# Running the four value-matmul blocks of a head group together in one slot instead of spreading them over four

## The chip, the cores and the metric

The kernel runs on one core of a Trainium2 chip. A core has five engines that run their own instruction streams and meet through semaphores: TensorE (PE, with its weight loads shown apart as PEld), VectorE (DVE), ScalarE (ACT), GpSimd (POOL) and SyncE (SP), which here only issues DMAs. The metric is the device time of the program in microseconds (us), lower is better.

## The reference

Eight sequences of 512 tokens and 128 channels go through one adaptive-layernorm block: causal attention with 16 heads of width 16, then a small gated feed-forward part.

```
x: (8, 512, 128)      mod = (silu(c) @ wmod) -> sa, ca, ga, sb, cb, gb per batch
h = layernorm(x) * (1 + ca) + sa
q, k, v = h @ Wq, h @ Wk, h @ Wv            # each (512, 256), 16 heads of 16
scores  = q k^T / sqrt(8), causal mask
out     = softmax(scores) @ v               # per head
x = x + ga * (out @ Wo)
h = layernorm(x) * (1 + cb) + sb
x = x + gb * sigmoid(xr @ W_r^T) * (relu(xk @ W_k^T)^2 @ W_v^T)
```

Here xr and xk mix each token of h with the token before it. The change touches only where the product softmax(scores) @ v stands in TensorE's instruction order.

## The kernel before

**Iterations, groups, slots.** The program is a software pipeline written out by hand. `body(t)` runs for t = -1 to 9, with t = 2 to 5 as a hardware loop of four passes. Each body has four groups g = 0 to 3 (four heads each), and each group has 12 slots, three for each head. Groups that have first-pass work are numbered through below as 4t + g, so there are 32 of them, of which the fourth and later also hold value matmuls.

**What a slot does on TensorE.** `p2_unit` (line 421) writes transposed scores S^T of the group two places back into one of two PSUM banks `st`. `p1_unit` (line 444) writes scores of the present group into one of three PSUM banks `sq`. The three slots of a head have 512, 384 and 128+256 columns. Both are bf16. ACT takes each `st` unit by an exponential into `probs` (line 580), DVE takes each `sq` unit by a masked row maximum (line 775).

**Credits.** With two `st` banks, the p2 unit of slot n waits until ACT has finished the exponential of slot n-2 (semaphore `exp_done`). With three `sq` banks, the p1 unit of slot n waits until DVE has finished the maximum of slot n-3 (`max_done`). Within a slot p2 is issued first, then p1, and TensorE takes its instructions in the order written.

**Value matmuls.** `pv_block(t, tv, g, kb)` (line 459) multiplies the exponentials of the group three places back by the values, for key block kb = 0 to 3, with 512, 384, 256 and 128 columns. The operands are fp32. It is four matmuls, one for each head, whose outputs go to four different 32-partition parts of the bank `po`, so they use four different 32-column parts of the array; each becomes two MATMUL rows in the trace, so a block is 8 rows. All four blocks accumulate into `po`. Block 3 signals `po_ready`; ACT then copies `po` to `out_t` (line 597) after the exponential of slot 11, and TensorE transposes that in the unit `OT` (line 476), in slot 1 or 2 of the next group. GpSimd zeroes the masked part of each key block first (line 939, semaphore `masked`).

**Other units.** Everything else on TensorE (normalized input transposes HT and H2T, projections Q, K, V, output projection WO, feed-forward units KT, R, KV, and MT, the transpose of the row maxima) is placed by the table `SPARE` at a (group, slot), after the p1 unit of that slot and before any value block there. ACT reads such a unit one slot later. In group 0, ACT thus writes `h2T` (line 629) after the exponential of slot 7, and `shift_tmp` (line 606) after those of slots 8 and 9. In group 1, ACT writes the second bf16 part of Q (`mid_part`, line 675) after the exponential of slot 7, and it needs DVE's `rest` (line 816). In group 2 the second half of Q is handled in the same way, after slot 8. In group 3 the unit WO (line 516, 16 MATMUL rows) stands in slot 8 and needs ACT's copy of the unit OB1 (line 670).

**From one group to the next.** p2 of a group needs three small DMAs `q_stack<-shift_T` (line 330) that carry the row maxima: unit MT at slot 5 or 6 on TensorE, copied by ACT (line 637), then issued by SP. SP issues in its own order. In groups 2 and 3 it also writes the projections to DRAM (`stacks_dram<-parts`, line 346), and reads them back as stacks (line 318); the read for the next iteration's group 0 waits until the write of group 2 has landed, and in group 3 the three small DMAs are issued behind that read.

Of the kernel before, what the change touches and what calls it, by code (L numbers as in the profile page):

```python
# [61 lines left out]
UNIT_AT = {**TURNS, **SPARE}  # L62


PV_SLOT = 7
COPY_SLOT = 11
MAXES_SLOT = 2
MASKS_FIRST = (1, 0, 1, 1)
# [16 lines left out]
def build(nc, x, cond_mod, qk_weights, weights, out):  # L85
# [3 lines left out]
    TT = N // P  # L89
# [9 lines left out]
    with ExitStack() as ctx:  # L99
# [132 lines left out]
        def works(b):  # L232
            return 0 <= b < B
# [5 lines left out]
        def left(t, db, n):  # L239

            return UNITS * (t + db - taken(t)) + n

        def group_at(g, lag):

            return (g - lag) // STEPS, (g - lag) % STEPS

        def spare_at(g, slot, t):
            return [u for u in UNIT_AT if UNIT_AT[u][:2] == (g, slot) and works(t + UNIT_AT[u][2])]
# [142 lines left out]
        def _(pe):  # L391
# [8 lines left out]
            def gate_units():  # L400

                pe.wait_ge(s_gate_T, 1)
                for n, bank in enumerate(gate_bank):
                    for i in range(4):
                        last = nc.tensor.matmul(bank[:, i * C:(i + 1) * C], lhsT=gate_wide[:, 4 * n + i, :],
                                                rhs=ident_f[:, :], start=True, stop=True)
                    last.then_inc(s_gate_units, 1)

            def p2_unit(t, tv, g, slot):
                db, pg = group_at(g, 2)  # L410
                if not works(t + db):
                    return
                h, j = divmod(slot, 3)
                if slot == 0:
                    pe.wait_ge(shift_loaded[pg], 48 * (tv + db + 1))
                unit = SLOTS * pg + slot
                if UNITS * (t + db) + unit >= ST:
                    pe.wait_ge(exp_done, left(t, db, unit - ST + 1))
                ps = st_bank[slot % ST]
                for kb, at in (((0, 0),), ((1, 0),), ((2, 0), (3, 2 * P)))[j]:  # L420
                    last = nc.tensor.matmul(ps[:, at:at + N - kb * P],  # L421
                                            lhsT=k_stack[0:SHIFTED, pg, h, kb * P:(kb + 1) * P],
                                            rhs=q_stack[0:SHIFTED, pg, h, kb * P:N], start=True, stop=True)
                last.then_inc(st_ready, 1)

            def p1_unit(t, tv, g, slot):
                if not works(t):
                    return
                h, j = divmod(slot, 3)
                if t == 0 and g == 0 and slot == 0:  # L430
                    pe.wait_ge(s_gates, len(gate_bank))
                    pe.wait_ge(read["K1"], 1)
                    pe.wait_ge(s_first_stack[0], 16 * 2 * len(Q_PARTS))
                elif slot == 0:
                    pe.wait_ge(stacked[g], 16 * 2 * (tv + 1))
                unit = SLOTS * g + slot
                if UNITS * t + unit >= SQ:
                    pe.wait_ge(max_done, left(t, 0, unit - SQ + 1))
                ps = sq_bank[slot % SQ]
                for qb, at in P1_BLOCKS[j]:  # L440
                    end = at + (qb + 1) * P
                    if slot == SLOTS - 1 and qb and works(t + group_at(g, 2)[0]):
                        last.then_inc(stack_used, 1)
                    last = nc.tensor.matmul(ps[:, at:end], lhsT=q_stack[0:STACK, g, h, qb * P:(qb + 1) * P],  # L444
                                            rhs=k_stack[0:STACK, g, h, 0:(qb + 1) * P], start=True, stop=True)
                last.then_inc(sq_ready, 1)

            def pv_block(t, tv, g, kb):

                db, pg = group_at(g, 3)  # L450
                if not works(t + db):
                    return
                if kb == 0:
                    if works(t - 1):
                        pe.wait_ge(read[f"OT{g}"], tv)
                    pe.wait_ge(read["V1" if pg >= 2 else "V0"], tv + db + 1)
                pe.wait_ge(masked, TT * (STEPS * (tv + db) + pg) + kb + 1)
                for h in range(GH):
                    last = nc.tensor.matmul(po_bank[h * VW:(h + 1) * VW, kb * P:N],  # L459
                                            lhsT=v_ones[:, kb, pg * GH + h, :],  # L460
                                            rhs=probs[:, pg % 2, h, KB[kb]:KB[kb + 1]],
                                            start=kb == 0, stop=kb == TT - 1)
                if kb == TT - 1:
                    last.then_inc(po_ready, 1)
# [71 lines left out]
            def body(t, tv):  # L536
                for g in range(STEPS):
                    for slot in range(SLOTS):
                        p2_unit(t, tv, g, slot)
                        p1_unit(t, tv, g, slot)  # L540
                        if slot == ST - 1:
                            db, pg = group_at(g, 3)
                            if works(t + db):
                                if (works(t + group_at(g, 2)[0])) is False:
                                    pe.wait_ge(exp_done, left(t, db, SLOTS * (pg + 1)))
                                pe.sem_inc(exps_seen, 1)  # L546
                        if slot == MAXES_SLOT:
                            db, pg = group_at(g, 1)
                            if works(t + db):
                                if not works(t) or MAXES_SLOT < SQ - 1:  # L550
                                    pe.wait_ge(max_done, left(t, db, SLOTS * (pg + 1)))
                                pe.sem_inc(maxes_seen, 1)  # L552
                        for u in spare_at(g, slot, t):
                            spare_unit(u, t, tv)
                        if t == FIRST and (g, slot) == SPARE["K1"][:2]:
                            gate_units()
                        if PV_SLOT <= slot < PV_SLOT + TT:
                            pv_block(t, tv, g, slot - PV_SLOT)
                if t == LOOP_FIRST:
                    pe.sem_inc(exp_done, -UNITS)  # L560
                    pe.sem_inc(max_done, -UNITS)

            iterations(pe, body)


# [471 lines left out]
```

## Time and profile before

| | |
|---|---|
| median of 3 runs | 466.09 us |
| lowest and highest | 465.03 and 466.39 us |
| span of the profiled execution | 461.9 us |
| PE busy | 395.9 us (86%) |
| DVE busy | 343.3 us (74%) |
| ACT busy | 292.0 us (63%) |
| POOL busy | 206.9 us (45%) |
| value matmuls (line 459) | 1024 rows, 96.9 us busy |
| mean granted TensorE clock | 0.947 |

The profile is of one execution; its span runs from its first to its last instruction. Of the profiled execution no other time than the span is listed, and the median of the runs is 4.2 us above that span. A row's start and length overlap with those of its neighbours, since matmuls are pipelined: how long TensorE needs for a piece of work is read here from one row's start to the next row's start. In a timeline, "idle before" and a releaser stand in brackets where the engine waited.

### The profile page before, as it was taken

Reading aid. Unit: us, or ns where it says so; the run is one execution under the profiler, and the core shown is the slowest. Engines: PE = TensorE matmul, PEld = TensorE weight load, DVE = VectorE, ACT = ScalarE, POOL = GpSimd, SP = SyncE. Lnnn points to the kernel's source line nnn. Section 1 sums busy time; section 2 is a strip of 40 time slices with the busy share of each in tenths; the row PEclk is TensorE's granted clock in tenths of the full one; section 3 lists DMA queues with packets and bytes.
Section 4 is the critical chain, followed back from the end, with each engine's and each line's share of the span. In section 5 each row is a group of like instructions: output and inputs, shape, how many; then the busy total and the mean of one; then the engine's idle time right before and its main releaser. Section 6 shows DMA issues by size and latency. Waiting matters only on the chain. (4 is left out here: it accounts for less than half of the span.)

```text
span 461.9 us, 9637 instructions
## 1 busy us (share of the span) xinstructions
PE 395.9 (86%) x2844; PEld 200.2 (43%) x2844; DVE 343.3 (74%) x1360; ACT 292.0 (63%) x606; POOL 206.9 (45%) x395
## 2 busy tenths in 40 slices
PE   2656786999899998999899989998999899989735
PEld 2332422344444554455445544545454445443323
DVE  5667585688898879887988888888888698851122
ACT  1240382677587768776787768785878486757311
POOL 6341243255455545455544644564555335425310
PEclk9985597999999999999999999999999999998985
DMA  3135345235532373327422662256325632100000
GB/s 120 40 103 182 131 139 202 99 104 179 197 116 99 123 243 139 102 94 240 180 92 92 205 221 99 92 180 227 103 82 170 220 106 80 56 3 25 23 1 23
DMA packets 48727, 56.95 MB, mean 123 GB/s; under 512 B 5688, under 2 KB 42552, under 8 KB 48696
## 3 DMA queue, kind: packets, MB, share of 16 engines
q1 hardware_dynamic: 48696, 56.58, 36.4%
q8 instruction: 14, 0.23, 0.2%
q14 instruction: 17, 0.14, 0.1%
HBM read 28.91 MB, written 25.69 MB: 118 GB/s over the span
## 5 line engine op out<-in xcount | busy, mean ns | idle before, releaser
L775 DVE CUSTOM_DVE_ANT_0 sq<-sq,causal 128x512 f32<-128x512 f32 (+3 forms) x512 | 241.2, 512 | 57.4 <-PE sq L444 55.2
L580 ACT ACTIVATE probs<-st 128x384 f32<-128x384 f32 (+1 forms) x384 | 197.3, 530 | 97.7 <-PE st L421 94.5
L421 PE MATMUL st<-q_stack,k_stack 99*128 99x512 bf16 (+3 forms) x512 | 136.8, 309 | 24.4 <-DMA q_stack<-shift_T 13.9
L444 PE MATMUL sq<-k_stack,q_stack 96*128 96x512 bf16 (+3 forms) x512 | 136.6, 311 | 9.7 <-DMA k_stack<-parts 3.7
L421 PEld LDWEIGHTS st<-q_stack,k_stack 99*128 99x128 bf16 x512 | 42.6, 98 | 127.4 <-ACT probs L580 81.1
L459 PE MATMUL po<-probs,v_ones 128*32 128x512 f32 (+3 forms) x1024 | 96.9, 453 | 0.9 <-POOL probs L939 0.9
L939 POOL TENSOR_SCALAR_AFFINE_SELECT probs<-probs 128x512 f32<-128x512 f32 x128 | 77.8, 635 | 44.3 <-PEq L546 44.3
L775 DVE DVE_READ_ACCUMULATOR2_ANT max_row<- 128x1 f32 x512 | 73.3, 143 | 0.0
L444 PEld LDWEIGHTS sq<-k_stack,q_stack 96*128 96x128 bf16 x512 | 45.6, 100 | 35.4 <-DVE max_row L775 14.5
L954 POOL TENSOR_TENSOR parts<-rest,parts 128x512 bf16<-128x512 f32 x32 | 37.0, 1157 | 39.7 <-ACT parts L675 39.7
L918 POOL TENSOR_SCALAR shift<-max_row 128x16 bf16<-128x16 f32 x32 | 8.3, 259 | 67.8 <-PEq L552 67.3
L459 PEld LDWEIGHTS po<-probs,v_ones 128*32 128x32 f32 x1024 | 20.6, 108 | 39.5 <-issue 34.6
L495 PE MATMUL spare<-hT,w_qk 128*128 128x512 f32 x60 | 33.5, 641 | 1.0 <-ACT hT L629 1.0
L816 DVE TENSOR_TENSOR rest<-spare,parts 128x512 f32<-128x512 f32 x30 | 20.7, 690 | 13.4 <-ACT parts L649 13.4
L947 POOL TENSOR_SCALAR var_eps<-mean_var 128x4 f32<-128x4 f32 x16 | 3.7, 229 | 58.7 <-DVE mean_var L720 58.7
L649 ACT CAST parts<-spare 128x512 bf16<-128x512 f32 x30 | 17.5, 583 | 15.7 <-PE spare L495 14.9
L675 ACT CAST parts<-rest 128x512 bf16<-128x512 f32 x32 | 19.7, 614 | 5.2 <-DVE rest L816 5.1
L482 PE MATMUL spare<-ident_f,x_norm 128*128 128x128 f32 x64 | 11.4, 306 | 12.4 <-DVE x_norm L727 12.4
L597 ACT COPY out_t<-po 128x512 f32<-128x512 f32 x32 | 18.6, 580 | 4.1 <-PE po L459 4.1
L476 PE MATMUL po<-ident_f,out_t 128*128 128x128 f32 x128 | 19.4, 274 | 0.9 <-ACT out_t L597 0.8
L727 DVE TENSOR_SCALAR x_norm<-x_in,mean_var,rstd 128x128 f32<-128x128 f32 x32 | 17.3, 820 | 3.1 <-POOL rstd L948 3.1
L503 PEld LDWEIGHTS spare<-w_rest,hT_v 128*128 128x128 f32 x128 | 18.3, 209 | 2.0 <-issue 0.4
(90 smaller groups left out, 411.8 us busy)
## 6 DMA issues: line engine op xcount, KB each, us to landing
stacks_dram<-parts SPq DMA_DIRECT2D x30, 384.0 KB, 3.2
q_stack<-stacks_dram SPq DMA_DIRECT2D x30, 384.0 KB
k_stack<-stacks_dram SPq DMA_DIRECT2D x30, 384.0 KB
stacks_dram<-parts SPq DMA_DIRECT2D x30, 256.0 KB, 3.5
stacks_dram<-parts SPq DMA_DIRECT2D x30, 128.0 KB, 3.6
x_in<-in_x_dram SPq DMA_DIRECT2D x8, 256.0 KB, 2.8
x_res<-in_x_dram SPq DMA_DIRECT2D x8, 256.0 KB, 2.7
out_dram<-y SPq DMA_DIRECT2D x8, 256.0 KB, 2.7
```

The lines of the kernel that those rows point to most:

```text
L421: last = nc.tensor.matmul(ps[:, at:at + N - kb * P], lhsT=k_stack[0:SHIFTED, pg, h, kb * P:(kb + 1) * P], rhs=q_stack[0:SHIFTED, pg, h, kb ...
L444: last = nc.tensor.matmul(ps[:, at:end], lhsT=q_stack[0:STACK, g, h, qb * P:(qb + 1) * P], rhs=k_stack[0:STACK, g, h, 0:(qb + 1) * P], sta ...
L459: last = nc.tensor.matmul(po_bank[h * VW:(h + 1) * VW, kb * P:N], lhsT=v_ones[:, kb, pg * GH + h, :], rhs=probs[:, pg % 2, h, KB[kb]:KB[kb ...
L476: last = nc.tensor.transpose(ps[:, i * P:(i + 1) * P], out_t[:, i * P:(i + 1) * P], ident_f[:, :])
L495: last = nc.tensor.matmul(ps[:, :], lhsT=w_qk[:, i, half * P:(half + 1) * P], rhs=hT[:, :], start=True, stop=True)
L580: nc.scalar.activation(probs[:, pg % 2, h, lo:hi], st_bank[slot % ST][:, 0:hi - lo], ACT.Exp, scale=SCALE).then_inc(exp_done, 1)
L597: nc.scalar.copy(out_t[:, :], po_bank[:, :]).then_inc(out_t_ready, 1)
L675: nc.scalar.copy(parts[:, i, half, 1, :], rest[:, i, :]).then_inc(mid_done[u], 1)
L775: last = nc.vector.tensor_tensor_reduce(out=row, in0=row, in1=causal[:, N - (qb + 1) * P:N], scale=1.0, scalar=LOWEST, op0=ALU.add, op1=AL ...
L816: nc.vector.tensor_tensor(rest[:, i, :], ps[:, :], parts[:, i, half, 0, :], ALU.subtract).then_inc(read[u], 1)
L939: nc.gpsimd.affine_select(out=d, in_=d, compare_op=ALU.is_ge, fill=0.0, base=0, pattern=[[0, GH], [1, P]], channel_multiplier=-1).then_inc ...
L954: nc.gpsimd.tensor_tensor(parts[:, i, half, 2, :], rest[:, i, :], parts[:, i, half, 1, :], ALU.subtract).then_inc(lo_done[u], 1)
```

## The change

The constant `PV_SLOT` is replaced by a table that says which key blocks run at which slot. Before, block kb ran at slot 7 + kb. Now all four run at slot 10, behind that slot's p2 and p1 units. No instruction is added or removed, no wait is changed, and the other engines' streams are the same.

```diff
-PV_SLOT = 7
+PV_AT = {10: (0, 1, 2, 3)}
...
-                        if PV_SLOT <= slot < PV_SLOT + TT:
-                            pv_block(t, tv, g, slot - PV_SLOT)
+                        for kb in PV_AT.get(slot, ()):
+                            pv_block(t, tv, g, kb)
```

On TensorE in group 1 of the loop, from slot 7 to the first rows of slot 11, before (st0 and st1 are the two banks of p2, sq0 to sq2 the three of p1):

```order
L421 MATMUL st1<-q_stack,k_stack 128x384
L444 MATMUL sq1<-k_stack,q_stack 128x384
L457 ISA
L459 MATMUL po<-probs,v_ones 32x512 x4
L421 MATMUL st0<-q_stack,k_stack 128x256
L421 MATMUL st0<-q_stack,k_stack 128x128
L444 MATMUL sq2<-k_stack,q_stack 128x128
L444 MATMUL sq2<-k_stack,q_stack 128x256
L457 REGISTER_ALU
L459 MATMUL po<-probs,v_ones 32x384 x4
```

The same place in the changed kernel, up to the first of the value blocks:

```order
L421 MATMUL st1<-q_stack,k_stack 128x384
L444 MATMUL sq1<-k_stack,q_stack 128x384
L421 MATMUL st0<-q_stack,k_stack 128x256
L421 MATMUL st0<-q_stack,k_stack 128x128
L444 MATMUL sq2<-k_stack,q_stack 128x128
L444 MATMUL sq2<-k_stack,q_stack 128x256
L421 MATMUL st1<-q_stack,k_stack 128x512
L444 MATMUL sq0<-k_stack,q_stack 128x512
L421 MATMUL st0<-q_stack,k_stack 128x384
L444 MATMUL sq1<-k_stack,q_stack 128x384
L457 ISA
L459 MATMUL po<-probs,v_ones 32x512 x4
```

Four slots of score units (8 to 10 behind 7) now follow each other with nothing between them. Behind them, before slot 11, come the four value blocks:

```order
L459 MATMUL po<-probs,v_ones 32x512 x4
L457 REGISTER_ALU
L459 MATMUL po<-probs,v_ones 32x384 x4
L457 REGISTER_ALU
L459 MATMUL po<-probs,v_ones 32x256 x4
L457 REGISTER_ALU
L459 MATMUL po<-probs,v_ones 32x128 x4
L421 MATMUL st1<-q_stack,k_stack 128x256
L421 MATMUL st1<-q_stack,k_stack 128x128
```

In the changed kernel no score unit stands between the value blocks, and slot 11 follows the last of them.

## Rows read from the trace of the kernel before

**Rows 1.** The page, part 1: busy us (share of span), instructions.
```profile
PE 395.9 (86%) x2844; PEld 200.2 (43%) x2844; DVE 343.3 (74%) x1360; ACT 292.0 (63%) x606; POOL 206.9 (45%) x395
```
**Rows 2.** Windows of one loop pass; busy us per engine, granted clock, DMA share, GB/s.
```profile
222.27:250.28 28.01, 27.63 (x206) 14.94 (x206) 25.07 (x104) 22.61 (x47) 15.62 (x34) 1.00 0.32 107
250.28:269.95 19.67, 18.17 (x145) 8.37 (x144) 15.64 (x69) 13.24 (x29) 9.40 (x15) 1.00 0.62 209
```
**Rows 3.** Timeline of PE, group 2's MT and the next group 0 (start, length, row).
```profile
250.28 0.24 PE L487 MATMUL spare<-ident_b,shift 128*48 128x128 bf16 x1
...
269.96 0.39 PE L421 MATMUL st<-q_stack,k_stack 99*128 99x512 bf16 x1 [1.13 <-DMA q_stack<-shift_T]
```
**Rows 4.** Timeline of SP between the two.
```profile
252.12 1.82 SPq L330 DMA_DIRECT2D q_stack<-shift_T  x3
254.14 3.91 SPq L346 DMA_DIRECT2D stacks_dram<-parts  x6
...
260.45 0.82 SPq L318 DMA_DIRECT2D q_stack<-stacks_dram  x1
...
262.09 1.82 SPq L330 DMA_DIRECT2D q_stack<-shift_T  x3
```
**Rows 5.** Timeline of PE in a group 1, slots 7 to 11.
```profile
239.16 0.33 PE L421 MATMUL st<-q_stack,k_stack 99*128 99x384 bf16 x1
239.33 0.33 PE L444 MATMUL sq<-k_stack,q_stack 96*128 96x384 bf16 x1
239.58 1.07 PE L459 MATMUL po<-probs,v_ones 128*32 128x512 f32 x8
240.58 0.34 PE L421 MATMUL st<-q_stack,k_stack 99*128 99x256 bf16 x2
...
241.80 0.39 PE L421 MATMUL st<-q_stack,k_stack 99*128 99x512 bf16 x1
...
243.70 0.34 PE L421 MATMUL st<-q_stack,k_stack 99*128 99x256 bf16 x2
```
**Rows 6.** Timeline of PE at the last group's value blocks.
```profile
433.98 2.36 PE L459 MATMUL po<-probs,v_ones 128*32 128x512 f32 x32 [0.93 <-POOL probs L939]
```
**Rows 7.** Timeline of ACT in that group 1; exponentials of slots 6 to 9.
```profile
239.34 0.61 ACT L580 ACTIVATE probs<-st 128x512 f32<-128x512 f32 x1
...
239.98 0.49 ACT L580 ACTIVATE probs<-st 128x384 f32<-128x384 f32 x1
240.70 0.62 ACT L675 CAST parts<-rest 128x512 bf16<-128x512 f32 x1 [0.23 <-DVE rest L816]
241.22 0.48 ACT L580 ACTIVATE probs<-st 128x384 f32<-128x384 f32 x1
242.23 0.60 ACT L580 ACTIVATE probs<-st 128x512 f32<-128x512 f32 x1 [0.52 <-PE st L421]
```
**Rows 8.** Timeline of ACT in the group 0 before it, slots 7 and 8.
```profile
229.14 0.78 ACT L629 ACTIVATE h2T<-spare,mod_T 128x512 f32<-128x512 f32 x1
230.04 0.49 ACT L580 ACTIVATE probs<-st 128x384 f32<-128x384 f32 x1
```
**Rows 9.** Timeline of PE in that group 0, p1 of slot 7 and slot 11.
```profile
228.41 0.33 PE L444 MATMUL sq<-k_stack,q_stack 96*128 96x384 bf16 x1
...
232.78 0.34 PE L421 MATMUL st<-q_stack,k_stack 99*128 99x256 bf16 x2
```
**Rows 10.** Timeline of PE in the group 2 after it, slots 7 and 11.
```profile
251.06 0.33 PE L444 MATMUL sq<-k_stack,q_stack 96*128 96x384 bf16 x1
...
255.44 0.34 PE L421 MATMUL st<-q_stack,k_stack 99*128 99x256 bf16 x2
```
**Rows 11.** Timeline of ACT in that group 2, exponential of slot 7.
```profile
252.00 0.49 ACT L580 ACTIVATE probs<-st 128x384 f32<-128x384 f32 x1
```
**Rows 12.** Windows around the first value block of the first group without first-pass work.
```profile
414.00:416.00 2.00, 0.63 (x5) 0.38 (x5) 0.85 (x3) 0.84 (x2) 1.43 (x5) 1.00 0.00 0
416.00:419.00 3.00, 3.00 (x19) 0.62 (x21) 0.00 (x0) 1.31 (x3) 2.34 (x5) 0.54 0.01 1
```

## The prediction

> **What bounds the kernel now.** I read the page's busy shares first, then the windows of one loop pass, then TensorE's timeline, and last ACT's beside it. The page says that TensorE is the busiest engine, with 395.9 of 461.9 us, ahead of DVE with 343.3 and ACT with 292.0 [rows 1]. The printed chain of waits covers only a few per cent of the span here, so it decides nothing. The windows show that a loop pass of 47.7 us has two parts with different limits [rows 2]. From the start of group 0 to the MT unit of group 2, TensorE is busy in 27.63 of 28.01 us: this stretch is as long as TensorE's list of work, plus whatever it waits. From that MT unit to the next group 0 it takes 19.67 us, and TensorE stands 1.13 us at the end, waiting for the DMA of the shifts [rows 2, 3]. SP's own queue explains this wait: its shifts of group 2, the write of six pieces at 254.14, the read back at 260.45 and the shifts at 262.09 form one chain that starts from that MT unit [rows 3, 4]. So work saved on TensorE counts only in group 0, group 1 and the first half of group 2, and value blocks of groups 2 and 3 lie in a stretch that the DMAs set. There, up to 1.13 us may also be lost without any effect.
>
> **What the change takes away.** Blocks that stand alone cost a switch on each side. In group 1, p1 of slot 7 starts at 239.33 and slot 11 at 243.70, so slots 8 to 10, the rest of slot 7 and four blocks take 4.37 us [rows 5]. The first block alone takes 0.25 us from p1's start to its own (0.17 is what a unit of that size takes between p2 and p1) and 1.00 us from there to the next unit. The row of the last group is the new order already: its four blocks have nothing between them and last 2.36 us [rows 6], of which the last 0.07 us overlap what follows, because the first block's row also lasts 1.07 while the next unit starts after 1.00 [rows 5]. So I take 2.29 us from the first value row to the next unit, plus 0.08 for the switch ahead, 2.37 in all. Spread out, the four blocks cost 4.37 less the units alone: at 0.17 us for 384 columns, p1 of slot 7 takes 0.17, slots 8 and 10 with 768 columns 0.34 each and slot 9 with 1024 some 0.45, together 1.30, which leaves 3.07. The saving is 0.7 us a group if nothing waits. The loop has an instruction that sets a register ahead of each block, which the last group may lack; at 0 to 0.1 us each this is at most 0.3 a group, and I take 0 since TensorE's queue is full there.
>
> The Trainium skill has a rule for this. TensorEngine Tiling (Array Packing), section Key Properties, says that a change of tiling mode drains TensorE. The trace agrees with 0.08 us ahead of a block and some 0.1 behind it; by that rule alone, with three switches fewer a group, the kernel gets faster. I keep it as a rival below.
>
> **What it adds.** Slots 7 to 10 now follow each other with no value block in between. TensorE would need 0.33 to 0.45 us for each, but p2 of slot n needs the exponential of slot n-2, and ACT is now what sets the pace. From ACT's end to the matmul I add 0.05 us, an estimate by the other direction: p2 of slot 9 ends at 242.19 and its exponential starts at 242.23 [rows 5, 7]. ACT's instructions and their order do not change, so I lay the new order over the old rows.
>
> Group 1: slot 7 is issued by 239.49. p2 of slot 8 needs the exponential of slot 6, which ends at 239.95, so it starts at 240.00, and p1 is through at 240.34. p2 of slot 9 needs that of slot 7, which ends at 240.47: 240.52, through at 240.96. p2 of slot 10 needs that of slot 8, and this one comes late also in the new order: ACT is in the cast of Q until then, which itself waits for DVE's `rest`, and the exponential runs from 241.22 to 241.70 as before [rows 7]. So p2 of slot 10 starts at 241.76 and p1 at 241.93. The value blocks start 0.25 later, at 242.18, and slot 11 at 244.47. Before it was 243.70 [rows 5]: 0.77 us later. TensorE stood 0.5 + 0.2 + 0.8 us and won 0.7.
>
> Group 0: ACT has the copy to h2T until 229.92 ahead of the exponential of slot 8; its successor may start about 0.1 before a row's end. So this exponential, which before waited for its matmul and started at 230.04 [rows 8], runs from 229.81 to 230.30. p2 of slot 10 starts at 230.35, p1 at 230.52, the blocks at 230.77, slot 11 at 233.07. Before it was 232.78 [rows 9]: 0.28 us later.
>
> Group 2: slot 9 starts at 252.54, after the exponential of slot 7 that ends at 252.49 [rows 11], slot 10 right behind it at 252.98, the blocks at 253.40 and slot 11 at 255.70, against 255.44 [rows 10]: 0.26 us later. This is behind the MT unit and so hidden by the 1.13 us.
>
> Group 3: WO moves ahead of all blocks and then has to wait for ACT's copy of OB1, which the first block covered until now. By the same steps this eats what the blocks win, and slot 11 comes within 0.1 us of before; it lies under the DMA wait too.
>
> Behind the blocks nothing changes by itself. In the old rows ACT and DVE wait for TensorE there (the exponential of slot 9 waited 0.52 us for its matmul [rows 7]), so both have room, and what is late stays late: in groups 0 and 1 TensorE has no idle time in which to catch up. The copy of `po` and the transposes behind it keep their distance to slot 11. GpSimd's masks are done well before slot 10, so the waits on them vanish, which is worth nothing, since TensorE hardly waited for them.
>
> **The sum.** Steady iterations t = 2 to 6: 5 x (0.28 + 0.77) = 5.25 us. At t = 1, group 1 is like the steady one, +0.77; at t = 7, group 0 is, +0.28. Four groups in which ACT has no such extra work (t = 1 group 0, t = 7 groups 1 to 3) come out near even, between -0.4 and +0.1 each, by the same steps; together -0.5. Then there are two groups without first-pass work. In the first of them TensorE's granted clock falls to 0.54 after it had stood for most of 414 to 416 us [rows 12], and the first value block pays for that now. In the new order the blocks start some 2.3 us later; if the clock is back they gain up to 0.4, if it is not they cost up to 1.9 more; I take +0.3. The second, +0.2. In all 5.25 + 0.77 + 0.28 - 0.5 + 0.5 = 6.3 us. The profiled span of 461.9 becomes 468.2. The median of the runs lies 4.2 us above the span, which gives 472.4 us.
>
> The forecast's own range: 0.05 us wrong in each of four waits in the 12 groups that carry the sum is 2.4 us, and the clock of the tail is good for -0.7 to +1.6: 469.5 to 475.5.
>
> **Rivals.** First, the switches decide, and ACT's pace does not: if p2 of slots 8 to 10 finds its bank free, all of 0.7 us is won in the groups 0 and 1 of seven iterations, 9.8 us, and 1.4 in the tail: 455 us. For it speak TensorE's 99% busy share in the first stretch [rows 2] and the rule above; against it, that the exponentials end where rows 7 put them and only two `st` banks exist. I give it 0.12, since parts of my replay may be pessimistic. Second, both are of one size: if group 1 loses only what group 0 does and the groups with little ACT work win 0.4, the sum is about 5 x 0.56 + 0.56 - 2 = 1.4 us: within 0.3%, which is 1.4 us and about what a measurement of this kernel can tell from no change. 0.10, about 466.5. Third, the burst starves DVE and ACT: for 2.4 us they get no unit, DVE holds at most three (0.6 us each) and ACT two (0.4 to 0.5 us each). If what they miss comes back as a wait of TensorE in slots 0 to 5 of the next group, at 0.5 us in 14 groups that is 7 us more: 479. It decides from where DVE's list is longer than the stretch; its 25.07 of 28.01 us [rows 2] leave 2.9 us, so I give 0.08. A fall of the clock in the loop would cost more, but it stayed at 1.00 over the 1.13 us gap [rows 2]; 0.02, in with the third.
>
> **Chances and range.** Forecast 0.70, first rival 0.12, second 0.10, third 0.08. The forecast counts wholly as slower. So faster by over 0.3% has 0.12, within 0.3% 0.10, slower 0.78. The range for 8 in 10 goes from 467.0, inside the gap to the second rival, to 476.5.
>
> **What would show it.** In the changed trace, ACT's exponentials should head the waits of TensorE's weight loads and matmuls in slots 8 to 10, with about 1.5 us a group 1; the 32 value rows should last 2.3 to 2.4 us in one piece; slots 0 of the loop's group 0 should still end their wait on the DMA of the shifts, with 0.9 us in place of 1.13; and a loop pass should take about 48.8 us in place of 47.7. If a pass is below 47.7, or TensorE does not wait for ACT in group 1 ahead of the blocks, the prediction is wrong. If the pieces behind the blocks show new waits for DVE, the third rival is at work.

## The result and the profile after

The changed kernel takes 470.4 us in the median of 12 runs, where the forecast said 472.4; the kernel before takes 466.0 us in 12 runs beside it. Two of the changed kernel's runs, 474.6 and 474.9 us, fell into a slower state with a lower granted clock, and the ratio of the other runs is 1.0079 with a 95% interval of 1.0045 to 1.0112. So the change costs 3.7 us by the ratio and 4.4 us by the medians: slower, as forecast, where the forecast said 6.3. The profiled execution has a span of 465.2 us against 461.9.

The page of the changed kernel, part 1 (busy us, share of the span, instructions):

```profile
PE 384.2 (83%) x2844; PEld 211.4 (45%) x2844; DVE 342.0 (74%) x1360; ACT 285.6 (61%) x606; POOL 206.9 (44%) x395
```

TensorE is 11.7 us less busy than in [rows 1], the other engines issue the same instructions, and yet the span is longer. So the switches are saved, and what is saved comes back as waiting. What TensorE waits for in all, before and then changed (us, times, longest), shows on which engine:

```profile
PE st L421 <- ACT probs L580: 9.9, 32, 0.6
PE st L421 <- ACT probs L580: 20.1, 53, 0.8
```

The windows of one loop pass of the changed kernel show where (window, length, busy us of PE, PEld, DVE, ACT, POOL, granted clock, DMA share, GB/s); the first is from group 0 to the MT unit of group 2:

```profile
224.85:253.94 29.09, 27.23 (x206) 15.62 (x206) 24.46 (x96) 22.26 (x48) 15.33 (x34) 1.00 0.31 106
253.94:273.50 19.56, 17.42 (x145) 9.22 (x144) 16.14 (x76) 12.62 (x29) 9.43 (x15) 1.00 0.62 207
```

The first stretch is 29.09 us long where it was 28.01, with TensorE less busy; the second is as long as before, within 0.11 us [rows 2]. The timeline of TensorE at a group 1 of the changed kernel (start, length, row, idle before):

```profile
242.20 0.33 PE L444 MATMUL sq<-k_stack,q_stack 96*128 96x384 bf16 x1
242.89 0.34 PE L421 MATMUL st<-q_stack,k_stack 99*128 99x256 bf16 x2 [0.36 <-ACT probs L580]
...
243.40 0.39 PE L421 MATMUL st<-q_stack,k_stack 99*128 99x512 bf16 x1
...
244.64 0.34 PE L421 MATMUL st<-q_stack,k_stack 99*128 99x384 bf16 x1 [0.63 <-ACT probs L580]
244.81 0.33 PE L444 MATMUL sq<-k_stack,q_stack 96*128 96x384 bf16 x1
245.07 2.36 PE L459 MATMUL po<-probs,v_ones 128*32 128x512 f32 x32
247.36 0.34 PE L421 MATMUL st<-q_stack,k_stack 99*128 99x256 bf16 x2
```

From p1 of slot 7 to slot 11 it is 5.16 us here and 4.37 in [rows 5]: 0.79 longer, forecast 0.77. The steps in between also fall where the prediction laid them. Counted from p1 of slot 7, slots 8, 9 and 10 start at 0.69, 1.20 and 2.44 us and the blocks at 2.87; the prediction has 0.67, 1.19, 2.43 and 2.85. The value blocks last 2.36 us in one piece, with 2.29 to the next unit, as in [rows 6]. ACT in the same stretch:

```profile
242.85 0.49 ACT L580 ACTIVATE probs<-st 128x384 f32<-128x384 f32 x1
243.57 0.62 ACT L675 CAST parts<-rest 128x512 bf16<-128x512 f32 x1 [0.23 <-DVE rest L816]
244.10 1.40 ACT L580 ACTIVATE probs<-st 128x384 f32<-128x384 f32 x3
247.74 0.49 ACT L580 ACTIVATE probs<-st 128x384 f32<-128x384 f32 x1 [2.23 <-PE st L421]
```

The cast sits between the exponentials of slots 7 and 8, as in [rows 7]. Slot 10 starts at 244.64, just after the first of the three exponentials that begin at 244.10. Then ACT stands 2.23 us during the value blocks. It is first too slow and then without work, and TensorE pays for the first.

At the end of the pass the DMA wait is there as before, and shorter (1.13 us in [rows 3], forecast 0.9):

```profile
273.52 0.39 PE L421 MATMUL st<-q_stack,k_stack 99*128 99x512 bf16 x1 [0.66 <-DMA q_stack<-shift_T]
```

The four groups of a pass, from p1 of one group's slot 0 to that of the next, as the median of the loop's four passes, then the mean of these passes, and the time from group 31 to the end, all of one profiled execution, in us:

| | group 0 | group 1 | group 2 | group 3 | mean pass | from group 31 to the end |
|---|---|---|---|---|---|---|
| before | 10.89 | 11.78 | 11.74 | 13.30 | 47.75 | 63.74 |
| changed | 11.24 | 12.56 | 12.00 | 13.03 | 48.86 | 60.69 |
| forecast difference | +0.28 | +0.77 | +0.26 | hidden | +1.05 | +0.5 |

The groups are close to the forecast. The end is not: it was to lose 0.5 us and has won 3.05.

### The profile page after: what moved, and what is told of

Same layout as the page of the kernel before. It is cut to its first block and busy times, and to the rows that moved or that the text cites. A ratio compares the mean times of both kernels' runs of the same rounds, so it can differ in the third digit from the quotient of the medians.

```text
span 465.2 us, 9637 instructions
## 1 busy us (share of the span) xinstructions
PE 384.2 (83%) x2844; PEld 211.4 (45%) x2844; DVE 342.0 (74%) x1360; ACT 285.6 (61%) x606; POOL 206.9 (44%) x395
## 5 line engine op out<-in xcount | busy, mean ns | idle before, releaser
L775 DVE CUSTOM_DVE_ANT_0 sq<-sq,causal 128x512 f32<-128x512 f32 (+3 forms) x512 | 238.4, 512 | 64.0 <-PE sq L444 61.5
L580 ACT ACTIVATE probs<-st 128x384 f32<-128x384 f32 (+1 forms) x384 | 193.3, 529 | 107.5 <-PE st L421 105.1
L421 PE MATMUL st<-q_stack,k_stack 99*128 99x512 bf16 (+3 forms) x512 | 135.3, 306 | 36.1 <-ACT probs L580 20.1
L459 PE MATMUL po<-probs,v_ones 128*32 128x512 f32 (+3 forms) x1024 | 75.6, 436 | 0.9 <-POOL probs L939 0.9
L775 DVE DVE_READ_ACCUMULATOR2_ANT max_row<- 128x1 f32 x512 | 71.3, 139 | 0.0
L459 PEld LDWEIGHTS po<-probs,v_ones 128*32 128x32 f32 x1024 | 30.0, 109 | 47.1 <-issue 40.5
L516 PE MATMUL spare<-wo_gated,o_feat 128*128 128x128 f32 x128 | 16.2, 280 | 4.3 <-issue 4.3
```

Source lines behind the costliest of these rows:

```text
L421: last = nc.tensor.matmul(ps[:, at:at + N - kb * P], lhsT=k_stack[0:SHIFTED, pg, h, kb * P:(kb + 1) * P], rhs=q_stack[0:SHIFTED, pg, h, kb ...
L580: nc.scalar.activation(probs[:, pg % 2, h, lo:hi], st_bank[slot % ST][:, 0:hi - lo], ACT.Exp, scale=SCALE).then_inc(exp_done, 1)
L775: last = nc.vector.tensor_tensor_reduce(out=row, in0=row, in1=causal[:, N - (qb + 1) * P:N], scale=1.0, scalar=LOWEST, op0=ALU.add, op1=AL ...
```

## The experiments

The theory: in slots 8 to 10 TensorE goes at the pace of ACT's exponentials, with two `st` banks; groups 2 and 3 lie under the DMA chain from MT. The main rival: the burst itself starves ACT and DVE, wherever it stands. A third question came with the result: what won 3 us at the end. All kernels were timed against the kernel before. The first four share one chip and its runs of before; the next four and the last three ran on another chip, each of these two sets beside its own runs of before. The columns in us are of one profiled execution each. The edits give each group its own table:

```diff
-PV_AT = {10: (0, 1, 2, 3)}
+SPREAD = {7: (0,), 8: (1,), 9: (2,), 10: (3,)}
+PV_AT = (<group 0>, <group 1>, <group 2>, <group 3>)
...
-                        for kb in PV_AT.get(slot, ()):
+                        for kb in PV_AT[g].get(slot, ()):
```

Below, "S" is `SPREAD`, "10" is all four blocks at slot 10, and "7" all four at slot 7.

| experiment | groups 0 to 3 | ratio to before (95%) | group 0 | group 1 | mean pass | from group 31 |
|---|---|---|---|---|---|---|
| changed kernel | 10, 10, 10, 10 | 1.0079 (1.0045 to 1.0112) | 11.24 | 12.56 | 48.86 | 60.69 |
| groups 0 and 1 only | 10, 10, S, S | 1.0230 (1.0190 to 1.0271) | 11.14 | 12.56 | 49.24 | 65.15 |
| groups 2 and 3 only | S, S, 10, 10 | 0.9946 (0.9918 to 0.9974) | 10.91 | 11.78 | 47.70 | 61.12 |
| cast later | 10, 10, 10, 10 | 1.0012 (0.9981 to 1.0044) | 11.26 | 11.89 | 48.20 | 60.75 |
| group 1 at slot 7 | S, 7, S, S | 0.9958 (0.9930 to 0.9987) | 10.85 | 11.37 | 47.45 | 63.71 |
| group 3 only | S, S, S, 10 | 0.9945 (0.9914 to 0.9975) | 10.88 | 11.78 | 48.29 | 61.05 |
| all at slot 7 | 7, 7, 7, 7 | 1.0152 (1.0110 to 1.0194) | 12.09 | 11.29 | 49.06 | 64.22 |
| before, cast later | S, S, S, S | 1.0018 (0.9991 to 1.0044) | 11.04 | 11.78 | 48.29 | 63.63 |
| mix | S, 7, S, 10 | 0.9850 (0.9803 to 0.9896) | 10.99 | 11.37 | 47.38 | 59.98 |
| mix, again | S, 7, S, 10 | 0.9871 (0.9827 to 0.9914) | 10.88 | 11.37 | 47.21 | 61.26 |
| mix, group 2 at 7 | S, 7, 7, 10 | 0.9884 (0.9847 to 0.9921) | 11.00 | 11.37 | 47.22 | 60.09 |
| mix, group 2 at 10 | S, 7, 10, 10 | 0.9892 (0.9850 to 0.9934) | 10.98 | 11.37 | 47.49 | 59.98 |

**Groups 0 and 1 only.**

> Value blocks together at slot 10 in groups 0 and 1 only, spread over slots 7 to 10 in groups 2 and 3. Theory (ACT sets the pace of slots 8 to 10, and groups 2 and 3 lie under the DMA chain from MT2): a loop pass takes 48.7 us, as in the fully changed kernel (48.6 to 48.8) and against 47.7 before; the median is 3.5 to 6 us above the kernel before. Rival (the burst itself starves ACT and DVE wherever it stands, so each of the four groups pays a quarter): a pass of about 48.2 us and half the loss, 2 us.

The loss is all there: groups 0 and 1 take 11.14 and 12.56 us, and the rival's pass of 48.2 us is refuted. But the pass is 49.24 us where 48.6 to 48.8 was expected, and the time is 10 us above before, not 3.5 to 6. The expectation had no term for the gain that group 3 brings the changed kernel (below) and that is missing here. Another part is the granted clock, which fell twice between group 8 and group 31 in this execution. One of the two, windows from the fall on:

```profile
176.60:180.00 3.40, 3.38 (x14) 2.71 (x15) 2.71 (x15) 0.61 (x2) 2.31 (x5) 0.52 0.42 153
180.00:184.00 4.00, 3.81 (x27) 2.34 (x26) 3.50 (x14) 4.00 (x9) 3.42 (x9) 0.98 0.37 150
```

It begins at the end of the DMA wait ahead of that group 0:

```profile
176.62 0.50 PE L421 MATMUL st<-q_stack,k_stack 99*128 99x512 bf16 x1 [1.30 <-DMA q_stack<-shift_T]
```

0.52 is the lower of TensorE's two levels, 1.2 GHz, for nearly all of the window. That group 0 took 12.52 us in place of 11.14, so this fall cost 1.4 us. The 11.6 us by which this span exceeds that of before lie in four places: 7.3 in the five steady iterations, with this fall in them; 1.8 between groups 28 and 31, with the other; 1.4 from group 31 on, where the clock in the 8 us behind MT was 0.57 against 0.79 before; and 1.1 ahead of group 8. The mean granted clock of all six runs is 0.934 to 0.940, where the runs of before on that chip have a median of 0.943. So falls are likely a part of the time in all of them, but only the profiled execution shows them one by one, and why this order has more of them stays open.

**Groups 2 and 3 only.**

> Value blocks together at slot 10 in groups 2 and 3 only, spread in groups 0 and 1. Theory: a loop pass stays at 47.6 to 47.7 us, group 2 is 0.26 us longer from first-pass unit to first-pass unit (12.0 against 11.74) and group 3 as much shorter, since the wait for the shift DMA takes it up; the time is within 0.3% of before, or up to 2 us less through the tail. Rival (the burst costs in each group): a pass of 48.2 us and 2 us more.

The pass is 47.70 us against 47.75: whatever groups 2 and 3 win or lose in the loop is taken up by the DMA wait, and group 2 is 0.26 us longer, as expected (12.00 against 11.74). The kernel is 0.5% faster, a little more than the 2 us that were allowed for, and the parts from group 31 on are 2.6 us shorter. So the gain of the end belongs to one of these groups.

**Group 3 only.**

> Value blocks together at slot 10 in group 3 alone, where WO then stands ahead of all four; the rest spread. Theory: in the loop nothing changes (a pass of 47.6 to 47.7 us), but WO runs one value block earlier, so DVE's sum and statistics after it are done about 1.2 us earlier against slot 11; in the first group without first-pass work, where no DMA covers it, GpSimd's chain to MT and so slots 6 and 7 of TensorE come 1.2 us earlier: 1 to 3 us below before, the more the less often the clock falls there. Rival (the gain of the variant with groups 2 and 3 is from group 2): no difference to before.

It has the whole gain, 0.9945 and 2.7 us from group 31 on, and nothing of it from groups 0 to 2, where this kernel is the kernel before. Its mean pass of 48.29 us, against 47.6 to 47.7 expected, has one fall of the clock in it, behind a DMA wait of 2.06 us; the groups themselves are as before. The rival that group 2 did it falls. The other kernels agree: from group 31 to the end the eight executions with group 3 at slot 10 take 59.98 to 61.26 us, and the five without it 63.63 to 65.15.

**The changed kernel with ACT's cast one slot later.**

```diff
+MID_AT = {at if u != "Q0" else (1, 8): u for at, u in MID_AT.items()}
```

> The changed kernel, but in group 1 ACT casts the second part of Q after the exponential of slot 8 and no longer after that of slot 7. Theory: then the exponential of slot 8 no longer waits for DVE's rest, p2 of slot 10 starts 0.8 us earlier, and group 1 takes 11.7 to 11.8 us in place of 12.56; a loop pass is about 47.9 us, and the median 4 to 5.5 us below the changed kernel, so within 0.5% of before. Rival (starving by the burst): the order of ACT's work ahead of the burst does not matter, group 1 stays at 12.5 and the time at that of the changed kernel.

Group 1 falls from 12.56 to 11.89 us (expected 11.7 to 11.8), and the ratio to before from 1.0079 to 1.0012. That is 3 us, where 4 to 5.5 were expected, and the two ratios come from different sets of runs. TensorE there:

```profile
240.99 0.34 PE L422 MATMUL st<-q_stack,k_stack 99*128 99x256 bf16 x2 [0.36 <-ACT probs L581]
...
241.50 0.39 PE L422 MATMUL st<-q_stack,k_stack 99*128 99x512 bf16 x1
...
241.95 0.33 PE L422 MATMUL st<-q_stack,k_stack 99*128 99x384 bf16 x1
...
242.50 2.36 PE L460 MATMUL po<-probs,v_ones 128*32 128x512 f32 x32
```

The wait of 0.63 us ahead of slot 10 is gone, and the burst is the same 2.36 us. This is the plainest sign that the order of ACT's work ahead of the burst makes the loss, and not the burst.

**The kernel before with the same edit**, as the control:

> The kernel before with ACT's cast of the second part of Q one slot later (the control for the same edit in the changed kernel). Theory: with the blocks spread TensorE never waited for that cast, so nothing changes: ratio 1.000 within its interval, group 1 11.7 to 11.8 us. Rival (the edit itself speeds the kernel, whatever the blocks do): 4 us below before.

It changes nothing: 1.0018 with an interval that holds 1, group 1 at 11.78 us as before. The mean pass of 48.29 us has a fall of the clock in it: behind a DMA wait of 1.70 us one group 0 took 12.56 us. The cast was free for as long as value blocks stood between the slots.

**Group 1 at slot 7.**

> All four value blocks together, but at slot 7, and in group 1 alone; the other groups spread as before. Theory: the burst now stands where ACT has two exponentials and the cast of Q to work off, so TensorE does not wait for the cast, and the three switches saved count: slot 11 comes 0.4 us earlier than in the kernel before, group 1 takes 11.4 us in place of 11.78, a loop pass 47.3, and the median is 2 to 3 us below before (ratio 0.994 to 0.997). Rival (starving by the burst): the same burst costs the same as at slot 10, 0.8 us a group, and the median is 5 us above before.

Group 1 takes 11.37 us, 0.41 less than before, with the same burst that costs 0.78 at slot 10. TensorE:

```profile
238.24 0.33 PE L444 MATMUL sq<-k_stack,q_stack 96*128 96x384 bf16 x1
238.49 2.36 PE L459 MATMUL po<-probs,v_ones 128*32 128x512 f32 x32
240.79 0.34 PE L421 MATMUL st<-q_stack,k_stack 99*128 99x256 bf16 x2
...
241.71 0.34 PE L421 MATMUL st<-q_stack,k_stack 99*128 99x384 bf16 x1
...
242.20 0.34 PE L421 MATMUL st<-q_stack,k_stack 99*128 99x256 bf16 x2
```

ACT works off its cast while the value blocks run, and slots 8 to 11 follow each other in 1.4 us with no wait over 0.2. From p1 of slot 7 to slot 11 it is 3.96 us, against 4.37 spread and 5.16 at slot 10.

**All groups at slot 7.**

> All four value blocks together at slot 7 in all four groups. Theory (ACT's pace): group 1 takes 11.4 us (0.4 less than before), but in group 0 the burst pushes the exponentials of slots 8 to 10 and the two mixture starts of ACT together behind it, and slot 0 of group 1 has to wait for the exponential of slot 10: group 0 0.8 us longer. A pass of 48.0 to 48.2 us, 1 to 3 us above before through the loop, less what the first and last groups win, 466 in all. Rival (only the number of switches counts): a pass of 46.3 us and 9 us below before.

Here the burst hurts group 0, 12.09 us against 10.89. TensorE and then ACT:

```profile
236.75 0.34 PE L421 MATMUL st<-q_stack,k_stack 99*128 99x256 bf16 x2 [0.60 <-ACT probs L580]
...
237.83 0.38 PE L421 MATMUL st<-q_stack,k_stack 99*128 99x512 bf16 x1 [0.57 <-ACT probs L580]
```

```profile
235.11 0.49 ACT L580 ACTIVATE probs<-st 128x384 f32<-128x384 f32 x1 [1.41 <-PE st L421]
235.50 0.71 ACT L606 ACTIVATE shift_tmp<-h2T,mu_not 128x512 f32<-128x512 f32 x1
236.11 0.59 ACT L580 ACTIVATE probs<-st 128x512 f32<-128x512 f32 x1
236.59 0.72 ACT L606 ACTIVATE shift_tmp<-h2T,mu_not 128x512 f32<-128x512 f32 x1
```

ACT stands 1.41 us during the burst and then has both copies between its exponentials, so slot 11 and the next slot 0 wait. One place thus serves one group and harms another. In group 1 ACT's cast stands in its list ahead of the exponentials whose units come behind the burst, so it is done during the burst; in group 0 the two copies stand behind those exponentials. Group 1 came out as expected (11.29 us, expected 11.4), group 0 was 1.2 us longer instead of 0.8, a pass took 49.06 us instead of 48.0 to 48.2, and the total was 7 us above before instead of 1 or less. The clock fell twice between groups 8 and 31 here, after DMA waits of 2.13 and 1.97 us, and the two groups 0 concerned took 13.05 and 12.86 us where others took 11.84 to 12.26; the expectation had no term for that.

**The mix**: group 0 spread, group 1 at slot 7, group 3 at slot 10.

> Group 0 and group 2 spread, group 1 all blocks at slot 7, group 3 all blocks at slot 10. Theory: the gains of the two add up, 0.4 us a pass from group 1 and the tail from group 3: a pass of 47.2 to 47.3 us and 4 to 5.5 us below before, ratio 0.988 to 0.992. Rival (each gain is only chance of the clock in the tail): ratio 0.995 as the single ones.

457.8 us against 465.3, ratio 0.9850 (expected 0.988 to 0.992). The mean pass is 47.38 us, the end 3.8 us shorter. It was run again beside two neighbours:

> The same kernel once more (group 0 and 2 spread, group 1 at slot 7, group 3 at slot 10), beside two neighbours. Theory: the gain holds, ratio 0.983 to 0.990. Rival (the first time was luck of the granted clock): 0.990 to 0.995.

459.1 against 464.6, 0.9871: the gain holds, though the interval of 0.9827 to 0.9914 still touches the rival's 0.990. The mix is 1.3 to 1.5% below before. Each of its parts had been seen alone, and the two ratios multiplied give 0.990, which only the second interval holds; so the first time had some luck in it. The profiled executions show one piece of this luck: from group 31 to the end they take 59.98 and 61.26 us, and 0.9 of the difference is the very last unit of TensorE (line 532), which took 1.16 us in one and 2.07 in the other with the granted clock.

> As the variant before, but group 2 too has all blocks at slot 7. Theory: in the loop group 2 lies under the DMA wait, so a pass stays at 47.2 to 47.3 us whatever group 2 does; only the last iteration, which has no DMA wait behind it, gains 0.3 to 0.5 us. Same time as the variant before, within 1 us. Rival (every group counts alike): 0.4 us a pass, 3 us less than the variant before.

> As the variant before last, but group 2 has all blocks at slot 10, where it is 0.26 us longer. Theory: hidden as well, a pass of 47.2 to 47.3 us and a DMA wait of 0.8 to 0.9 us in place of 1.1; same time within 1 us. Rival (every group counts alike): 0.26 us a pass, 2 us more.

Both neighbours ("the variant before" in these texts is the mix) lie within 0.4 us of it, 459.5 and 459.0, so the three can't be told apart. Their passes are 47.22 and 47.49 us against 47.21; the second has one DMA wait of 1.50 us in the loop where its others are 0.7 at most. What group 2 does is hidden, as far as these runs can tell.

## Why the prediction was right, and where it was off

The direction, the mechanism in groups 0 to 2 and the time within the stated range were right. The size came nearer than its parts deserve: the steady iterations lost 0.7 us more than forecast and the end 3.55 us less, so part of the one error hid in the other.

**Right: what bounds the two parts of a pass.** The first stretch took the loss in full, the second none; the variants with groups 0 and 1 alone and with groups 2 and 3 alone show both halves.

**Right: the saving of the switches.** 2.29 us from the first value row to the next unit, as read from the last group. The instruction ahead of each block that sets a register, which the prediction took at 0 us, adds nothing that these rows show.

**Right: ACT's pace, group by group.** +0.77, +0.28 and +0.26 us were forecast for groups 1, 0 and 2; from p1 of slot 7 to slot 11 they are +0.79, +0.29 and +0.25. In the single groups at the borders, group 1 of t = 1 lost 0.78 us (forecast 0.77) and group 0 of t = 7 lost 0.31 (forecast 0.28). In group 3 the wait ahead of WO ate the saving, with slot 11 0.12 us later than before (forecast: within 0.1). Group 0, here 4.66 us against 4.37 [rows 9]:

```profile
231.00 0.33 PE L444 MATMUL sq<-k_stack,q_stack 96*128 96x384 bf16 x1
...
233.37 2.36 PE L459 MATMUL po<-probs,v_ones 128*32 128x512 f32 x32
...
235.66 0.34 PE L421 MATMUL st<-q_stack,k_stack 99*128 99x256 bf16 x2
```

The five steady iterations were forecast at 5.25 us and lost 6.0 in the profiled execution (group 8 to group 28: 239.1 us before, 245.1 after). Groups 0 and 1 make up 5.5 of this. From slot 0 to slot 7 of group 0 three of the five passes took 6.10 to 6.16 us, where before it was 5.92 or 6.00: the unit H2T waited there for DVE. One of the three:

```profile
328.08 0.63 PE L482 MATMUL spare<-ident_f,x_norm 128*128 128x128 f32 x4 [0.20 <-DVE x_norm L727]
```

The forecast had nothing for that; the rivals below come back to it. Groups 2 and 3, forecast as hidden, lost the other 0.45, nearly all of it in the first and the last of the five.

**Off: the term for the end.** The step "then there are two groups without first-pass work", with +0.3 and +0.2 us, was mis-sized: the stretch from group 31 on won 3.05 us. The step on group 3 had seen that WO moves ahead of the blocks, and had looked only at TensorE's wait for OB1. It had not asked what DVE does with WO, and it took the fall of the clock behind MT [rows 12] as given. TensorE's slot 11 in group 31, before and then changed:

```profile
409.40 0.34 PE L421 MATMUL st<-q_stack,k_stack 99*128 99x256 bf16 x2
```

```profile
415.89 0.34 PE L421 MATMUL st<-q_stack,k_stack 99*128 99x256 bf16 x2
```

The timeline of DVE there, before and then changed:

```profile
408.77 0.69 DVE L823 TENSOR_TENSOR x<-spare,x_res 128x512 f32<-128x512 f32 x1
...
410.74 0.38 DVE L720 BATCH_NORM_AGGREGATE mean_var<-stats 128x2 f32<-128x6 f32 x4
```

```profile
413.99 0.69 DVE L823 TENSOR_TENSOR x<-spare,x_res 128x512 f32<-128x512 f32 x1
...
415.97 0.37 DVE L720 BATCH_NORM_AGGREGATE mean_var<-stats 128x2 f32<-128x6 f32 x4
```

So the aggregate that GpSimd waits for comes 1.34 us behind slot 11 before, and 0.08 behind it now: DVE works through WO's sum and statistics during the burst. GpSimd's chain to MT moves with it. TensorE at MT and slot 7 of the next group, before and then changed:

```profile
415.57 0.22 PE L487 MATMUL spare<-ident_b,shift 128*48 128x128 bf16 x1 [1.37 <-issue]
...
416.21 0.48 PE L421 MATMUL st<-q_stack,k_stack 99*128 99x384 bf16 x1
```

```profile
420.81 0.22 PE L487 MATMUL spare<-ident_b,shift 128*48 128x128 bf16 x1
...
421.52 0.49 PE L421 MATMUL st<-q_stack,k_stack 99*128 99x384 bf16 x3
```

From slot 11 to MT it was 6.17 us and is 4.92: 1.25 us won. In the loop the same head start is worth nothing, because the DMA wait covers it. TensorE's wait of 1.37 us ahead of MT is gone, and the clock did not fall behind it either; the windows of the changed kernel over the slots behind MT, where [rows 12] have 0.54:

```profile
421.50:425.00 3.50, 2.27 (x19) 0.81 (x21) 0.75 (x1) 3.12 (x7) 2.07 (x4) 1.00 0.02 3
425.00:428.00 3.00, 3.00 (x34) 1.73 (x27) 0.75 (x1) 2.09 (x6) 0.68 (x2) 1.00 0.31 88
```

From slot 7 to the next group's slot 0 it was 6.00 us and is 4.84, another 1.16. The next group lost 0.2, as forecast, and the last unit of the kernel (line 532) won 0.9, with the clock at its upper level. The sum is 3.1.

The other traces tell which of this is group 3's and which is chance. From slot 11 to MT all eight executions with group 3 at slot 10 take 4.91 to 4.93 us, and the four with group 3 spread 6.17 to 6.18. In the 8 us behind MT the granted clock is 1.00 in all eight, and 0.57 to 0.81 in the five others. From slot 7 to the next slot 0 the variant with group 3 alone takes 4.47 us against 6.00. Its 1.24 and 1.53 us, less 0.1 that it loses elsewhere, give the 2.7 that it wins from group 31 on. The last unit does not go with group 3. It took 1.16 us in seven of the thirteen executions, that with groups 0 and 1 only among them, and 2.07 in the other six, that with group 3 only among them. So 0.9 of the 3.05 us is luck of the granted clock.

With 6.0 for the steady iterations, 0.4 for those around them and -3.05 for the end, the span's 3.3 us come out.

**The rivals.** That the switches decide fell, although all of their saving is real. The one in which gain and loss cancel was further from the mechanism, but nearer in size than it deserved, through the end. (By its own sum of 1.4 us it stands at 467.5 us, not at the 466.5 that the prediction gives.) The starving burst fell with the cast and with slot 7: the burst cost 0.78 us in group 1 or won 0.41, by its place alone. In groups 1 and 2 all of the loss lies between p1 of slot 7 and slot 11; the pieces in front of that and behind it take the same time as before, within 0.02 us in nearly all passes. A small part of this rival is real all the same. Behind the burst of group 3, the H2T unit of the next group 0 starts 0.38 to 0.44 us after MT in three of the five passes above, in place of 0.17, and some passes show this in seven of the eight executions with group 3 at slot 10, but in the four where group 3 is spread only one pass does, and that one lies behind a fall of the clock. It is worth 0.2 us where it happens, not the 0.5 in every group that the rival asks for. New waits of TensorE for DVE's row maximum, 0.17 to 0.39 us in slot 8 of group 0, cost nothing that shows: slot 11 comes there where ACT's pace puts it.

## What to carry to other kernels

Work between two units of a pipeline with few buffers is also the time in which the consumer catches up. Before it is bunched, lay the consumer's own list beside it, slot by slot, and put the bunch where that list has its longest extra work behind units that are already delivered. Ask of every unit that changes place who reads its result: here the unit that moved ahead of the bunch won 2.4 us once, at the end of the kernel, where the forecast had a loss of 0.5.

## What the runs showed of the hardware

- The burst of 32 MATMUL rows takes 2.29 us to the next unit and 2.37 with the 0.08 ahead of it, while the same four blocks apart take 3.07 by the prediction's working. That is some 0.2 us for each of the three times fewer that TensorE goes from score units (bf16, whole array) to value blocks (fp32, four column parts) and back. Which of these differences costs the time, no run separates.
- The granted clock fell to its lower level right after some of the DMA waits ahead of a group 0: behind waits of 1.30 us (groups 0 and 1 only), 1.70 (before, cast later), 2.06 (group 3 only), 2.13 and 1.97 (all at slot 7). The length alone does not decide, since behind waits of 1.50, 1.88 and 2.16 us in other passes it stayed at 1.00. Five executions, the mix's second among them, had a fall ahead of group 28, behind waits of 1.59 to 2.08 us. A fall in the loop made its group 0 about 1.0 to 1.6 us longer. The changed kernel had none in the loop in its profiled execution. A version's time thus depends also on idle time that is otherwise hidden.

The fall in the variant with group 3 alone, behind the wait of 2.06 us:

```profile
272.30:275.90 3.60, 3.60 (x18) 3.18 (x18) 1.44 (x5) 1.35 (x3) 2.34 (x7) 0.53 0.40 146
275.90:284.00 8.10, 8.10 (x67) 3.28 (x66) 7.55 (x30) 7.58 (x16) 2.39 (x5) 1.00 0.21 76
```
